# Norm roots and the projection's tail by head pairs, query weights requested earlier, second token tile turned inside the context products

**Profile.** The page is one execution under the profiler, slowest core; times in us unless marked ns, Lnnn a source line. Parts: engine busy times, 40 slices in busy tenths (PEclk is TensorE's granted clock), DMA queues, the critical chain, the costliest instruction groups (busy, mean ns, idle before and its releaser), DMA issues.

```text
span 204.7 us, 3088 instructions; the slowest of 8 cores (199.6 to 204.7 us)
## 1 busy us (share of the span) xinstructions
PE 180.4 (88%) x1108; PEld 149.9 (73%) x1109; DVE 144.7 (71%) x274; ACT 133.2 (65%) x231; POOL 71.5 (35%) x70
## 2 busy tenths in 40 slices
PE   7879999988889999995981998899998789988993
PEld 7769999756789888763760997799997665455661
DVE  1478699689581687877355159799999887676961
ACT  3354950555966366768457547999987869449730
POOL 1830593456042052450157020000006754229410
PEclk9978999999969999999999589999999999999999
DMA  6999399998976612034796686143250759300002
GB/s 141 234 327 349 129 238 294 247 257 293 328 277 205 205 8 98 0 90 145 223 283 203 230 271 203 42 149 118 99 220 0 172 144 361 120 0 0 0 2 91
DMA packets 11919, 34.76 MB, mean 170 GB/s; under 512 B 1784, under 2 KB 3584, under 8 KB 11904
## 3 DMA queue, kind: packets, MB, share of 16 engines
q1 hardware_dynamic: 11152, 31.95, 51.2%
q10 hardware_dynamic: 752, 2.62, 4.2%
HBM read 34.08 MB, written 0.47 MB: 169 GB/s over the span
## 4 chain that ended last, share of the span: by engine, by line
PE 35%; DVE 18%; ACT 8%; issue 6%; POOL 6%; DMA 6%; SPq 1%; ACTq 0%; POOLq 0%; DVEq 0%
PE psum L68 8%; PE psum L69 7%; PE psum L70 7%; DMA f_raw<-in_w_ffn 6%; PE psum L1314 4%; DVE small L935 3%; PE psum L1406 3%; PE psum L1328 3%; DVE pt_lo L939 2%; ACT f_raw L608 2%; DVE w_lo L772 2%; PE psum L1399 2%; DVE qk_lo L791 1%; DVE qk_sin L806 1%; POOL small L482 1%
## 5 line engine op out<-in xcount | busy, mean ns | idle before, releaser
L454 POOL TENSOR_TENSOR w_lo<-w_raw,w_hi 128x1024 fp32r<-128x1024 f32 (+1 forms) x10 | 25.0, 2505 | 71.2 <-ACT w_hi L549 71.2
L549 ACT ACTIVATE w_hi<-w_raw 128x1024 fp32r<-128x1024 f32 (+2 forms) x24 | 24.3, 1018 | 5.9 <-DMA w_raw<-in_w_split 5.9
L772 DVE TENSOR_TENSOR w_lo<-w_raw,w_hi 128x1024 fp32r<-128x1024 f32 (+1 forms) x14 | 20.2, 1440 | 11.2 <-ACT w_hi L549 11.2
L68 PE MATMUL psum<-xt_hi,w_hi 128*128 128x224 f32 x64 | 18.7, 292 | 2.7 <-DVE v_lo L812 1.3
L608 ACT ACTIVATE f_raw<-f_raw 128x1024 f32<-128x1024 f32 x16 | 16.8, 1052 | 4.9 <-DMA f_raw<-in_w_ffn 4.9
L69 PE MATMUL psum<-xt_lo,w_hi 128*128 128x224 f32 x64 | 18.3, 286 | 0.0
L70 PE MATMUL psum<-xt_hi,w_lo 128*128 128x224 f32 x64 | 18.2, 285 | 0.0
L935 DVE TENSOR_REDUCE small<-psum 112x1 f32<-112x750 f32 x16 | 14.8, 933 | 2.1 <-PE psum L70 2.1
L656 ACT ACTIVATE prob<-psum,small 112x750 f32<-112x750 f32 x16 | 14.2, 887 | 3.1 <-DVE small L935 2.3
L1314 PE MATMUL psum<-idn,prob 112*125 112x112 f32 x96 | 13.5, 283 | 2.8 <-DVE pt_lo L939 1.9
L68 PEld LDWEIGHTS psum<-xt_hi,w_hi 128*128 128x128 f32 x64 | 13.0, 203 | 3.4 <-DVE v_lo L812 2.0
(11 more groups left out here) (198 smaller groups left out, 542.2 us busy)
## 6 DMA issues: line engine op xcount, KB each, us to landing
f_raw<-in_w_ffn SPq DMA_DIRECT2D x23, 512.0 KB, 5.0
w_raw<-in_w_split SPq DMA_DIRECT2D x21, 512.0 KB, 8.4
f_raw<-in_w_ffn ACTq DMA_DIRECT2D x5, 512.0 KB, 4.6
w_raw<-in_w_ffn SPq DMA_DIRECT2D x4, 512.0 KB, 5.9
tab<-in_xpos SPq DMA_DIRECT2D x2, 896.0 KB, 10.0
dmat<-pw_scr SPq DMA_DIRECT2D x1, 784.0 KB, 10.7
w_raw<-in_w_split SPq DMA_DIRECT2D x2, 384.0 KB, 6.1
ctx_raw<-in_ctx_t SPq DMA_DIRECT2D x3, 188.0 KB, 5.1
```

The source lines that it names most:

```text
L68: pe.matmul(out, l_hi, r_hi, start=start, stop=False)
L454: pool.tensor_tensor(flat(w_lo, n), flat(w_raw, n), raw(flat(w_hi, n)), ALU.subtract).then_inc(w_lo_pool, 1)
L549: act.activation(flat(w_hi, n), flat(w_raw, n), ACT.Copy).then_inc(w_hi_done, 1)
L772: dve.tensor_tensor(flat(w_lo, n), flat(w_raw, n), raw(flat(w_hi, n)), ALU.subtract).then_inc(w_lo_dve, 1)
```

**Timings so far.**

- time, median of 3 runs: 205.65 us (204.06 to 212.82)
- profiled execution: its own time / span of its slowest core: 206.6 us / 204.7 us
- spans of cores 0 to 7: 203.7, 200.0, 204.7, 204.0, 202.1, 200.7, 201.6, 199.6 us
- TensorE busy: 180.4 us, 88%
- VectorE / ScalarE / GpSimd busy: 144.7 us, 71% / 133.2 us, 65% / 71.5 us, 35%
- DMA: 34.76 MB, mean 170 GB/s

**Reference program.**

```python
# x (8, 224, 512), ctx_768 (8, 750, 384); every core has one of the 8 sequences
x = x + retention(layernorm(x))       # 8 heads; then per head and token a norm over 128 values
#   qkv = h @ w_qkv.T;  q, k = xpos(q, k);  out = (q k^T * scale * decay mask) v
#   y = (silu(h @ w_gated.T) * group_norm(out)) @ w_proj.T
x = x + cross_attention(layernorm(x), ctx_768)   # 8 heads of 64, softmax over 750 keys
#   q = h @ Wq; k = ctx @ Wk; v = ctx @ Wv; out = softmax(q k^T / 8) v @ Wo + bo
x = x + ffn(layernorm(x) * gamma + beta)         # 512 -> 2048 -> 512, gelu
#   activations rounded to 127 steps per row; weights w -> clip(round(w / mean|w|), -1, 1)
```

**Patch.**

- The group-norm root (`pow` on GpSimd) of heads 4 to 7 and the normalising of them become two steps of two heads. The second half of the projection becomes two steps of two heads each, over both token tiles. On VectorE `g_split` 1 moves ahead of `head_stats` 4 to 7.
- The two query pieces are requested after FFN piece 9 instead of 11. ScalarE splits them before it sums pieces 9 to 11. The `w_lo` of pieces 19 and 21 go from GpSimd to VectorE.
- The transposes of the second token tile stand between the second and third context chunk of the last context tile. The mean of the first FFN matrix is made after the context products; piece 14 is summed by VectorE; pieces 13 and 15 are summed behind query splits on ScalarE, and the first rounding and sign of a piece (`f_quant`, `f_sign` 0) move behind the first maxima and exponentials.

```diff
@@ -57,7 +57,9 @@
-LO_ON_POOL = (3, 5, 9, 11, 13, 15, 17, 19, 21, 23)
+LO_ON_POOL = (3, 5, 9, 11, 13, 15, 17, 23)
+SCAN_ON_DVE = 14
+NORM = ((0, 0, 4), (1, 0, 2), (1, 2, 4))
...
+
+        def scanned(i):
+
+            if i == SCAN_ON_DVE:
+                return f_abs_dve, 1
+            return f_abs, i + 1 - (i > SCAN_ON_DVE)
...
-                    sp.wait_ge(f_abs, F_BEFORE[n] + 1)
+                    sp.wait_ge(*scanned(F_BEFORE[n]))
...
             for n in range(2 * SLOTS, FIRST["wq"]):
                 load_piece(n)
-            for n in range(NF, NF + 4):
-                load_ffn(n)
+            load_ffn(NF)
+            load_ffn(NF + 1)
             for n in range(FIRST["wq"], FIRST["wo"]):
                 load_piece(n)
-            for n in range(NF + 4, 2 * NF):
+            for n in range(NF + 2, 2 * NF):
                 load_ffn(n)
             for n in range(2 * NF, 2 * NF + FSLOTS):
                 load_ffn(n)
@@ -474,14 +482,13 @@
-            for g in range(2):
-                pool.wait_ge(gn_var, 8 * g + 8)
-                pool.sem_inc(held_pool, 1)
-                pool.tensor_scalar(gn_ve[:, g], gn_mv[:, g, :, :, 1], EPS, None, ALU.add).then_inc(gn_eps, 1)
-                pool.wait_ge(gn_eps, g + 1)
-                pool.tensor_tensor(gn_rs[:, g], gn_ve[:, g], mhalf[:TT, 0:8].rearrange("p (t h) -> p t h", t=2), ALU.pow).then_inc(gn_rstd, 1)
-                if g == 0:
-                    w_split_lo(19)
+            for n, (g, a, b) in enumerate(NORM):
+                if a == 0:
+                    pool.wait_ge(gn_var, 8 * g + 8)
+                    pool.sem_inc(held_pool, 1)
+                    pool.tensor_scalar(gn_ve[:, g], gn_mv[:, g, :, :, 1], EPS, None, ALU.add).then_inc(gn_eps, 1)
+                    pool.wait_ge(gn_eps, g + 1)
+                pool.tensor_tensor(gn_rs[:, g, :, a:b], gn_ve[:, g, :, a:b], mhalf[:TT, 0:2 * (b - a)].rearrange("p (t h) -> p t h", t=2), ALU.pow).then_inc(gn_rstd, 1)
...
-            w_split_lo(21)
...
-            def normalise(g):
-                act.wait_ge(gn_shift, g + 1)
-                for h in range(4):
+            def normalise(n):
+                g, a, b = NORM[n]
+                act.wait_ge(gn_shift, n + 1)
+                for h in range(a, b):
...
-                     (bv_split, 2), (w, 19), (g_split, 0), (g_split, 1), (bv_split, 3), (table, ACT.Exp), (f, 5), (f, 6), (normalise, 1), (f, 7), (g_split, 2), (g_split, 3),
-                     (f, 8), (f, 9), (f, 10), (f, 11), (w, 20), (w, 21), (bv_split, NST - 2))
+                     (bv_split, 2), (w, 19), (g_split, 0), (g_split, 1), (bv_split, 3), (table, ACT.Exp), (f, 5), (f, 6), (normalise, 1), (normalise, 2), (g_split, 2), (g_split, 3),
+                     (f, 7), (f, 8), (w, 20), (w, 21), (f, 9), (bv_split, NST - 2))
...
             y_split(0)
+            f(10)
+            y_split(1)
+            bv_split(NST - 1)
+            f(11)
             f(12)
-            bv_split(NST - 1)
-            y_split(1)
+            q_split(0)
             f(13)
-            f(14)
+            q_split(1)
             f(15)
-            q_split(0)
-            q_split(1)
-            f_sign(0)
             exp(0, 0)
             exp(0, 1)
+            f_sign(0)
...
@@ -899,8 +908,8 @@
                         head_stats(i)
                     head_vars(0)
             in_order((normalise, 0), (bv_split, 2))
-            in_order((g_gate, 0), (g_gate, 1), (g_split, 0), (head_stats, 4), (head_stats, 5), (head_stats, 6), (head_stats, 7), (g_split, 1),
-                     (head_vars, 1), (bv_split, 3), (w_split_lo, 18), (normalise, 1), (g_gate, 2), (g_gate, 3), (g_split, 2), (g_split, 3))
+            in_order((g_gate, 0), (g_gate, 1), (g_split, 0), (g_split, 1), (head_stats, 4), (head_stats, 5), (head_stats, 6), (head_stats, 7),
+                     (head_vars, 1), (bv_split, 3), (w_split_lo, 18), (normalise, 1), (normalise, 2), (g_gate, 2), (w_split_lo, 19), (g_gate, 3), (g_split, 2), (g_split, 3))
 
 
             def y_sum(t):
@@ -946,7 +955,7 @@
 
             def f_mean(k):
                 dve.wait_ge(wf_tot, k + 1)
-                dve.tensor_reduce(w_tot[:, k:k + 1], P[:, 3 + k, 0:NF], AX.X, ALU.add).then_inc(wf_scale, 1)
+                dve.tensor_reduce(w_tot[:, k:k + 1], P[:, 4 * k, 0:NF], AX.X, ALU.add).then_inc(wf_scale, 1)
                 dve.wait_ge(wf_scale, 3 * k + 1)
                 dve.tensor_scalar(w_mean[:, k:k + 1], w_tot[:, k:k + 1], 1.0 / (D * HID), EPS, ALU.mult, ALU.max).then_inc(wf_scale, 1)
                 dve.wait_ge(wf_scale, 3 * k + 2)
@@ -958,7 +967,10 @@
                 dve.wait_ge(f_in[F_SLOT[n]], 16 * (F_ROUND[n] + 1))
                 dve.tensor_scalar(f_piece(n), f_piece(n), wq_inv[:, i // NF:i // NF + 1], MAGIC, ALU.mult, ALU.add).then_inc(wf_round, 1)
 
-            f_mean(0)
+            def f_scan(i):
+                dve.wait_ge(f_in[F_SLOT[i]], 16 * (F_ROUND[i] + 1))
+                dve.tensor_reduce(w_part[:, i:i + 1], f_piece(i), AX.X, ALU.add, apply_absolute_value=True).then_inc(f_abs_dve, 1)
+
             y_sum(0)
             y_stats(0)
             y_sum(1)
@@ -966,15 +978,18 @@
             y_stats(1)
             w_split_lo(20)
             y_scale(1)
+            bv_split(NST - 2)
             y_split(0)
-            bv_split(NST - 2)
             y_split(1)
+            f_mean(0)
+            w_split_lo(21)
             bv_split(NST - 1)
             q_split(0)
-            f_quant(0)
+            f_scan(SCAN_ON_DVE)
             q_split(1)
             row_max(0, 0)
             row_max(0, 1)
+            f_quant(0)
             f_mean(1)
             for h in range(1, H):
                 row_max(h, 0)
@@ -1217,18 +1232,20 @@
                     m = mm3(pe, P[:TT, bank, cols], s_hi[:, h % 2, tile], s_lo[:, h % 2, tile], v_hi[:, 0, v], v_lo[:, 0, v], True, t == 0)
                 mm3(pe, P[:TT, bank, cols], s_hi[:, h % 2, T:T + TT], s_lo[:, h % 2, T:T + TT], v_hi[:, 1, v], v_lo[:, 1, v], False, True).then_inc(pv_done, 1)
 
-            def context_values(s):
-                pe.wait_ge(*mix_free("b", s))
+            def context_values(s, chunks=(0, 1, 2)):
+                if 0 in chunks:
+                    pe.wait_ge(*mix_free("b", s))
                 keys = slice(s * ST, (s + 1) * ST)
-                for c in range(CC):
+                for c in chunks:
                     hi, lo, n = weight("wv", c // 2)
                     pe.wait_ge(*lo_made(n))
                     m = mm3(pe, P[:ST, mix_bank("b", s), :], c_hi[:, c, keys], c_lo[:, c, keys], hi[:, c % 2, :], lo[:, c % 2, :], c == 0, c == CC - 1)
-                m.then_inc(bv_full, 1)
+                if CC - 1 in chunks:
+                    m.then_inc(bv_full, 1)
 
             def turned_heads(u):
-                pe.wait_ge(nrm_act, 1 + u // 2)
-                pe.wait_ge(nrm_dve, 1 + u // 2)
+                pe.wait_ge(nrm_act, max(1, u))
+                pe.wait_ge(nrm_dve, max(1, u))
                 pe.wait_ge(*mix_free("t", u))
                 for j in range(2):
                     for t in range(NT):
@@ -1247,36 +1264,42 @@
 
             def weight_sums(k):
 
-                pe.wait_ge(f_abs, NF * (k + 1))
-                pe.matmul(P[:, 3 + k, 0:NF], ones[:, :], w_part[:, k * NF:(k + 1) * NF], start=True, stop=True).then_inc(wf_tot, 1)
-
-
-            for half, t in ((0, 0), (0, 1), (1, 0), (1, 1)):
-                if (half, t) == (1, 0):
+                for i in range(k * NF, (k + 1) * NF):
+                    if i == SCAN_ON_DVE or i == (k + 1) * NF - 1:
+                        pe.wait_ge(*scanned(i))
+                pe.matmul(P[:, 4 * k, 0:NF], ones[:, :], w_part[:, k * NF:(k + 1) * NF], start=True, stop=True).then_inc(wf_tot, 1)
+
+
+            for pair, t in ((0, 0), (0, 1), (1, 0), (1, 1), (2, 0), (2, 1)):
+                chunks = (slice(0, 4), slice(4, 6), slice(6, 8))[pair]
+                if (pair, t) == (1, 0):
                     turned_heads(2)
                     turned_heads(3)
-                    weight_sums(0)
                 tile = slice(t * TT, (t + 1) * TT)
-                for c in range(half * H // 2, (half + 1) * H // 2):
+                for c in range(chunks.start, chunks.stop):
                     hi, lo, n = weight("wp", c // 2)
                     if t == 0 and c % 2 == 0:
                         pe.wait_ge(g_lo_done, c // 2 + 1)
                         pe.wait_ge(*lo_made(n))
                     m = mm3(pe, P[:TT, Y_BANK[t], :], g_hi[:, c, tile], g_lo[:, c, tile], hi[:, c % 2, :], lo[:, c % 2, :], c == 0, c == H - 1)
-                if half == 1:
+                if pair == 2:
                     m.then_inc(y_full, 1)
-                elif t == 1:
+                elif (pair, t) == (0, 1):
                     m.then_inc(y_half, 1)
 
 
-            for t in range(NT):
-                context_values(NST - LATE + t)
+            def turned_sums(t):
                 pe.wait_ge(b_xn, t + 1)
```

(22 more changed lines are left out.)

**Forecast.** TensorE was taken to wait on late-requested query pieces; about 5 us of waiting, 3 of low clock and 1 from the roots make about 9, less 2.5 leaves 6.5 us: 199.2 us, 195.8 to 203.5 (8 in 10).

**Effect.** The kernel now needs 2.7% more time.

The changed kernel takes 213.04 us (median of 6 runs, 209.92 to 217.18) and the one before 205.36 us (median of 6, 204.06 to 212.82). The ratio is 1.027, 95% interval 1.021 to 1.034: slower, where 199.2 us was forecast. The ratio leaves runs out in which one die had a lower clock than the other, so it is smaller than the ratio of the medians; 0.0271 times 205.36 us is about 5.6 us. The profiled execution took 210.68 us, its slowest core (core 0) 208.8 us, the others 201.7 to 205.3 us.

A forecast was written before the change was run, and what follows sets the result against it.

The forecast's parts named there:

- The query pieces can be requested near 92 us and will be there in time.: Query-piece loads: buffers free near 92.8 us, request moved there from 97.78, landing near 99, before VectorE needs them.
- That takes away about 5 us of waiting for the second tile: TensorE's waits for the second token tile's normed sums (2.00 us) and split transposes (3.37 us): about 5 us removed.
- TensorE stays busy, so about 3 us of low clock go.: Query products at granted clock 0.63: the 8.0 us stretch would be about 5.0 at full clock, saving about 3 us.
- The roots by pairs, and one split less on GpSimd, start the projection's tail about 1 us earlier.: Projection's start: four heads' roots took 2.70 us; by pairs, with a GpSimd split gone, about 1 us more gained.
- 2.5 us are lost at the second weight sum: Last FFN pieces summed behind more work, piece 15 near 115 us, TensorE ready near 114.5; 2.5 us taken off the gain.
- The other side: FFN pieces land some 7 us later, TensorE's clock drops ahead of the second sum, about 207 us; slower by over 2%: 0.05.

**Why the prediction was wrong.**

The prediction said 199.2 us, 6.5 us faster; the kernel became about 5.6 us slower (ratio 1.027). From the end of the projection's first half to the first head's transposes of cross-attention, the median core took 30.1 us before and 34.8 us after. Two causes were shown.

The main one is TensorE's clock. TensorE now stands idle in one piece for 1.94 us ahead of the projection's second half (the tail), its granted clock falls to 0.50, the level of 1.2 GHz, and the first 6 to 14 of the tail's 24 products (by core) start 0.43 us apart instead of 0.23. The way from the tail's start to the turn (the transposing) of the first token tile takes 2.2 of the 4.7 us (9.97 us for 7.76), and 2.0 of them are the clock's, as it took 7.93 us with the clock kept. Eight products of ones put into that wait, with nothing else changed, kept the clock and took the ratio from 1.027 to 1.006.

The second is a collision of VectorE and GpSimd. GpSimd's two memsets of the query buffers now start within 0.1 us of the second token tile's normed sums on every core, and those sums take 3.32 us instead of 0.55. This added 1.1 us to the time between the turns of the two token tiles. It is also part of why the forecast gain did not come. With the memsets held until the sums are written the ratio was 1.011; this removes the whole collision, also what the kernel before had paid of it.

With both edits it was 0.979 (0.970 to 0.988), on another chip. Two edits together on the first chip, the memsets held and VectorE's split of weight piece 19 made earlier, gave 0.992 (0.987 to 0.997). What these two gains over the kernel before owe to the change is not shown, since the kernel before was not run with its own memsets held.

Step by step:

- *The query pieces can be requested near 92 us and will be there in time.* Right. They were requested at 91.19 us and split from 97.18 us, 8.1 us earlier than on the core read before (6.5 us earlier when counted from the end of the projection's first half).
- *That takes away about 5 us of waiting for the second tile* (2.00 us ahead of its turn, 3.37 us ahead of the query products). This step failed first. The early piece made VectorE free early, and its next instruction, the sums, then met both memsets, which the same root on GpSimd releases. Before, a late query piece had pushed the sums into the second memset on four of the eight cores, core 2 among them (0.95 to 2.04 us there), while the other four already paid the full 3.32 us. I had read the trace of core 2 alone and took its waits for those of the kernel. From the turn of the first tile to that of the second the median core needed 5.05 us before, 6.13 us after, and 3.35 us with the memsets out of the way. The 3.37 us ahead of the query products were core 2's too: from the second turn to these products it took 3.98 us there and 1.89 to 2.68 us on the other seven. It fell to 1.90 us on core 2, and the median went from 2.09 to 2.38 us. Both places together were worth 1.9 us on the median core even without the memsets (7.14 to 5.25 us), not 5. The Trainium skill describes the collision (SBUF — State Buffer, section Who interferes with whom): VectorE's `tensor_scalar` can enter a mode that needs the port pair shared with GpSimd, and whoever comes second waits for the whole instruction. The trace agrees: 3.32 us is the 0.55 us of the instruction and nearly the whole of two memsets of 1.58 us.
- *TensorE stays busy, so about 3 us of low clock go.* Failed, and this is the largest part of the loss. The low clock in the query products stayed (7.20 us on the median core, 7.09 us before, 5.46 us at full clock), and a second low stretch appeared in the tail on all eight cores, where none had one. Before the change, the time between the projection's two halves was two waits of about 1.15 us with 1.4 us of transposes and the weight sum between them, and the clock held. The change turns the heads pair by pair as they come and moves the weight sum away, so the work is done early and the last wait is one of 1.94 us. With the memsets held and these waits unchanged, one core of eight kept its clock, so the waits do not decide it alone, and what does was not found. The Trainium skill (TensorE: Matmul & The Clock Gate, section HAM oscillation — how this bites in real kernels) describes a kernel whose products start throttled behind each wait for a load, waits that are longer than this one. Here the products behind a wait of 1.94 us, and even of 1.25 us, started 0.43 us apart as well.
- *The roots by pairs, and one split less on GpSimd, start the projection's tail about 1 us earlier.* Failed. Two roots of half the size took 3.06 us where one took 2.70, the first of them 2.08 us, so the first pair came only about 0.6 us earlier. The price of 2.70 us that the step started from was itself no root's alone: on every core, before and after, the same root of heads 0 to 3 took 1.68 us, and that of heads 4 to 7 runs beside VectorE's split of piece 18 (1.21 us). Of the two roots of half the size, too, the one beside that split took 2.08 us and the other 1.00. No run moved that split away. Also, the split that left GpSimd now stands on VectorE between the gates of the two pairs, for 1.22 us, on the path. From the end of the first half to the tail it was 3.69 us before and 4.02 us after. With that split moved into VectorE's wait for the roots it was 3.47 us.
- *2.5 us are lost at the second weight sum* (the sum over the second FFN matrix, from which its mean is made). The place was right, and the mechanism in part. The last piece was expected to be summed near 115 us as before; on the slowest core it was summed at 122.81 us, 7.8 us later. With the two main causes out of the way, first scores to first transposes took 5.60 us on the median core against 4.23 us before, because VectorE rounds a piece that has not landed before it takes the mean. With the mean taken first it was 4.24 us, though the kernel's time did not tell the two apart. So the later FFN pieces cost up to 1.4 us at this place, and 0.7 us while the other two causes were there (4.88 us).
- *The other side*: the forecast's way to slower was FFN pieces coming so late that TensorE's clock falls at the second sum, and 207 us. This did happen on the slowest core, in small: core 0 stood 0.49 us for the second sum and 1.90 us for its mean, and its granted clock was 0.70 from 127 to 130 us, where the other seven cores had 1.00. It was not the main way, as the median core lost 0.7 us there. With loads and sums in the new order throughout, the kernel came below the time of the one before once the wait and the collision were dealt with.

Between 1 and 2 us of the 5.6 are not assigned: the stretch accounts for 4.7 us on the median core and for 3.7 us between the highest cores of the two profiles. Whether the two-step roots bring anything by themselves was not tried, nor was the old order of the transposes with all the rest kept. With the products of ones, the memsets held and the mean taken first, the query products still ran partly at the low clock on five of eight cores (7.1 us against 5.46 us); what tips a core to one side was not settled.

**What to carry to other kernels.**

When a load or an instruction is moved earlier, ask what its neighbours will then run beside: here two consumers of one root, a memset on GpSimd and a `tensor_scalar` on VectorE, had been kept apart, and that in part and on half of the cores, only by a late load. Work between two waits of TensorE may be worth more than its own time, since it parts the waits (read from the traces, not shown by a run of its own); before moving it, look whether what stays is one long wait ahead of a dense block, and fill it if nothing else can be done. Read the waits of all cores before one is priced: here the slowest core's differed from the others' by up to 2 us at the very place of the change. And before a fix is counted as making up for a change, run it on the kernel before as well: here the held memsets may have been a gain there too.

**What the runs showed of the hardware.**

- A wait of 1.25 us ahead of the projection's second half (the tail), with two waits of 0.62 and 0.38 us and 1.2 us of transposes just before it, was enough for the clock to fall on all eight cores, while two waits of about 1.15 us with 1.4 us of work between them did not do it on any.
- Waits of 0.51, 0.38 and 1.94 us at the same place made the clock fall on all eight cores of the changed kernel, and on seven of eight with the memsets held (tail to turn of the first tile 7.93 us on the eighth, 9.24 to 10.74 us on the seven).
- About 1.96 us of products of ones, behind waits of 0.50 and 0.38 us, kept the clock on all eight cores: tail to turn of the first tile took 7.92 to 7.96 us on every one, against 9.20 to 10.69 us without them.
- A `tensor_scalar` on VectorE that starts 0.1 us behind a memset on GpSimd does not get in between that memset and the next one: it took 3.32 us on each of the eight cores of the changed kernel, and 0.55 us with the memsets behind it.
- Splitting a root of 112x8 elements on GpSimd into two of 112x4 made it 0.36 us longer (3.06 against 2.70 us), and the first half took 2.08 us of that, so that it came only about 0.6 us earlier.
- GpSimd instructions that read small tiles were longer beside a VectorE `tensor_tensor` over two 128x1024 tiles (1.2 us): a root of 112x8 elements took 2.70 instead of 1.68 us, one of 112x4 2.08 instead of 1.00 us, and a `tensor_scalar` of 112x1 elements 1.00 instead of 0.23 us. It was so on each core where the two met; no run parted them on purpose.
